# Stage A of an attention and expert kernel: VectorE takes the norm of the next tile behind the softmax subtraction instead of ahead of it

**Profile.** One profiled execution on the slowest core, in us unless ns is written; L12 is line 12 of the kernel. 1 busy time (PEld: TensorE's weight loads), 2 busy tenths in 40 slices (PEclk: granted clock), 3 DMA queues, 4 the chain that ended last, 5 costly groups with the idle time before them and its releaser, 6 DMA issues.

```text
span 867.2 us, 22217 instructions
## 1 busy us (share of the span) xinstructions
PE 779.4 (90%) x6030; PEld 640.5 (74%) x6031; DVE 592.3 (68%) x2018; ACT 470.7 (54%) x1410; POOL 487.0 (56%) x692
## 2 busy tenths in 40 slices
PE   4899999999999999734999999999999999999995
PEld 2566666666666666523998998999899898888894
DVE  2578888888888888651565666666566566477886
ACT  2678888888888888622444444444444443233331
POOL 0126666666666666563555555555555556666766
PEclk9999999999999999955999999999999999999998
DMA  6345555555555555846644444444344443577885
GB/s 198 99 121 171 170 169 169 169 169 169 169 169 169 170 172 159 261 169 196 192 131 129 123 130 127 121 133 128 121 129 132 121 128 102 182 250 242 261 254 175
DMA packets 101890, 142.02 MB, mean 164 GB/s; under 512 B 16171, under 2 KB 83043, under 8 KB 101219
## 3 DMA queue, kind: packets, MB, share of 16 engines
q1 hardware_dynamic: 87523, 101.71, 39.7%
q0 software_dynamic: 14336, 39.94, 13.0%
HBM read 86.73 MB, written 58.82 MB: 168 GB/s over the span
## 4 chain that ended last, share of the span: by engine, by line
PE 40%; DMA 5%; issue 3%; DVE 3%; POOL 2%; SPq 1%; POOLq 0%; DVEq 0%; ACT 0%
PE bank L1196 9%; PE bank L1204 8%; PE bank L1218 6%; PE bank L1220 6%; PE bank L1211 4%; PE bank L1229 4%; DMA got<-yt_d 3%; DVE acc L1394 2%; DMA x2t<-xn2t_d 1%; PE bank L1267 1%; PE bank L1247 1%; POOL scaled L1330 1%; PE bank L1258 1%; PE bank L1254 1%; DMA xg<-xs_d 1%
## 5 line engine op out<-in xcount | busy, mean ns | idle before, releaser
L1319 POOL DMA_INDIRECT yt_d<-yo,name_i x160 | 158.0, 988 | 29.2 <-issue 20.2
L723 POOL DMA_INDIRECT xs_d<-rgu,sloti x128 | 127.5, 996 | 41.5 <-issue 31.9
L1364 DVE TENSOR_TENSOR h<-bank,gated 128x176 f32<-128x176 f32 x160 | 54.6, 341 | 90.9 <-ACT gated L1282 90.9
L1196 PE MATMUL bank<-down_w,rdt 128*128 x320 | 97.6, 387 | 18.4 <-issue 17.3
L1204 PEld LDWEIGHTS bank<-ht,rd_w 88*128 88x128 f32 x640 | 97.0, 192 | 8.4 <-issue 0.3
L1278 ACT ACTIVATE rdt<-bank 128x128 f32<-128x128 f32 x160 | 44.4, 278 | 103.4 <-PE bank L1204 103.4
L1282 ACT ACTIVATE gated<-bank 128x176 f32<-128x176 f32 x160 | 50.8, 318 | 89.2 <-PE bank L1220 88.6
L1204 PE MATMUL bank<-ht,rd_w 88*128 88x128 f32 x640 | 98.0, 275 | 0.0
L1317 POOL TENSOR_TENSOR fence<-ones 128x1 f32<-128x1 f32 x160 | 29.7, 185 | 120.2 <-DVE name_i L1354 119.9
L1353 DVE COPY yo<-bank 128x256 f32<-128x256 f32 x160 | 67.3, 420 | 24.5 <-PE bank L1196 24.5
L1359 DVE COPY ht<-bank 88x256 f32<-88x256 f32 x160 | 67.3, 421 | 22.5 <-PE bank L1211 13.4
(11 more groups left out here) (163 smaller groups left out, 1930.2 us busy)
## 6 DMA issues: line engine op xcount, KB each, us to landing
xg<-xs_d SPq DMA_DIRECT2D x160, 128.5 KB, 2.1
got<-yt_d SPq DMA_DIRECT2D x32, 512.0 KB, 4.2
raw<-in_raw SPq DMA_DIRECT2D x32, 496.0 KB
v<-v SPq DMA_DIRECT2D x128, 34.0 KB, 2.0
xs_d<-in_spare SPq DMA_DIRECT2D x4, 1028.0 KB, 7.0
xin<-in_x SPq DMA_DIRECT2D x32, 128.0 KB
ctxt<-in_ctxt SPq DMA_DIRECT2D x32, 128.0 KB
xres<-in_x SPq DMA_DIRECT2D x32, 128.0 KB
```

The source lines that it names most:

```text
L723: nc.gpsimd.indirect_dma_start(xs_d, bass.IndirectOffsetOnAxis(sloti[:, b, k:k + 1], 0), rgu[:, b, k, :], None)\
L1196: nc.tensor.matmul(y_ps[b], rdt[:, b, :], weight(down_w, DOWN), start=True, stop=True)\
L1319: nc.gpsimd.indirect_dma_start(yt_d, bass.IndirectOffsetOnAxis(name_i[:, b, :], 0), yo[:, b, :], None)\
```

**Starting point.**

- median of 3 runs: 867.18 us
- profiled execution: 868.9 us
- its span, first to last instruction: 867.2 us
- mean granted TensorE clock: 0.971
- TensorE matmul: 779.4 us busy, 90%
- TensorE weight load: 640.5 us, 74%
- VectorE: 592.3 us, 68%
- ScalarE: 470.7 us, 54%
- GpSimd: 487.0 us, 56%

**Task.**

```
xn1 = layernorm(x)
q = rms_norm(xn1 @ wq.T + bq) * gq;  k = rms_norm(ctx @ wk.T + bk) * gk;  v = ctx @ wv.T + bv
p = softmax(q . k / sqrt(16))                  # per sequence of 64 keys and per head
x1 = x + (p @ v) @ wo.T + bo
xn2 = layernorm(x1)
rg, ru = xn2 @ Rg.T, xn2 @ Ru.T;  scores = softmax(xn2 @ gate.T);  top 4 of 32 experts
expert e: (silu(rg @ Ug.T @ Cg.T) * (ru @ Uu.T @ Cu.T)) @ Rd.T @ Ud.T @ Cd.T
out = x1 + sum over the 4 experts of weight * expert + shared expert
```

**Patch.** In VectorE's list of a step, `norm1` moves from its place between `k_bias` and `soft_max` to the place between `soft` and `k_norm`. Nothing else is changed: every instruction, operand and semaphore stays.

```diff
                         norm1_stats(s, ph)
                         norm1_mean(s, ph)
                         k_bias(s, ph)
-                        norm1(s, ph)
                         soft_max(s, ph)
                         mean_square(s, ph)
                         o_norm(s, ph)
                         soft(s, ph)
+                        norm1(s, ph)
                         k_norm(s, ph)
                         gate_top(s, ph)
                         if not live(s - 4, TILES):
```

**Estimate beforehand.** Prediction: a ring of VectorE and GpSimd with the norm in it bounds stage A; raw weights bind next. -3.3 us in 22 steps plus 0.4 at the start gives -2.9: 864.3 us, range 858.0 to 869.0 (own range 861.0 to 865.4).

**Outcome.** The kernel now needs 1.0% less time.

The changed kernel takes 858.55 us (median of 6 runs, 854.91 to 861.87) against 867.49 us (6 runs, 867.01 to 869.14) beside it. The ratio is 0.9895, with a 95% interval of 0.9873 to 0.9917: 8.9 us faster. A later set on one chip gave 858.26 against 867.55, 0.9898 (0.9883 to 0.9914). The forecast was 864.3 in a range of 858.0 to 869.0. The range holds the time and the sign is right, but the gain is three times the 2.9 us forecast, and 858.55 lies beside the 858.2 of rival B.

A forecast was written before the change was run, and what follows sets the result against it.

The forecast's parts named there:

- rival B: Stage A: TensorE alone bounds, T at most 4.19 us; 858.2 us; chance 0.13 including times up to 861.0; sign: L551 unwaiting.
- The bound: Stage A's steady steps: VectorE and GpSimd in a ring with the norm, not TensorE, set 10.74 us a step.
- their ring: Stage A: VectorE and GpSimd, maximum to rqk to second norm to kb; without the norm 10.22 us in the slower kind.
- D: Rival: VectorE and GpSimd still set stage A's step, 10.52 us with 0.3 us wait; 862.8 us, within the forecast's 0.46.
- early step: Stage A step taken as TensorE held up by nothing: L532 at 8.35 us, whole step 10.31 us.
- The time freed: Ahead of L532 in stage A: all 0.43 us a step come free if nothing else is late.
- The new place's cover: Norm behind the subtraction, before the next turn of xn1: costs nothing, covered by 0.3 us.
- The start: Step 2: the norm's 0.40 us stands in VectorE's gapless queue to bo, which TensorE awaits; +0.4 us.
- what is late next: Down's product (L551) in stage A: raw weights become the bound, step 10.59 us, -3.3 us over 22 steps.
- T: Flight of the raw weights' load (496 KB) before L551: 4.40 and 4.54 us by kind of step, mean 4.47.
- The rule of the page: Skill's DMA fit, 2.0 us plus bytes over 436 GB/s: raw some 3.2 us, load hidden; set aside for measured 4.40 and 4.85.
- C: Rival, slower: xres load and first scatter delay raw in stage A, T = 4.85, step 10.97 us; 872.7 us, chance 0.14.

The follow-up runs named there:

- experiment 1: Changed kernel with the norm right behind the maximum of the scores, ahead of the mean square and on: 867.35 us, ratio 0.9985 of the kernel before.
- experiment 2: Changed kernel with the norm behind on and ahead of the subtraction: 858.76 us, ratio 0.9892 of the kernel before.
- experiment 3: Changed kernel plus a VectorE instruction of the norm's size, result unused, at the norm's old place: 861.62 us, ratio 0.9919 of the kernel before.
- experiment 5: Kernel before, norm at its old place, with raw's load issued ahead of the wait and store of xn2t: 866.82 us, ratio 0.9977.
- experiment 6: Changed kernel with the norm still further back, behind the router's maximum: 884.83 us, ratio 1.0164 of the kernel before.
- experiment 7: Changed kernel with raw's load issued late, behind the next xin and ctxt: 903.43 us, ratio 1.0385 of the kernel before.
- experiment 4: Changed kernel with raw's load issued ahead of the wait and store of xn2t: 858.35 us, ratio 0.9871 of the kernel before.
- experiment 10: Changed kernel with raw's load early, the early-load kernel run again beside the changed kernel: 856.66 us, ratio 0.9884 of the kernel before.

**Why the prediction was right, and where its size was wrong.**

*The bound* was named rightly: VectorE and GpSimd with the norm in their ring, not TensorE. Experiments 1, 2 and 3 show it by moving only that work, and 5 by taking raw out of the kernel before without touching the steady steps. D, a ring still binding without the norm, did not come: the second kind's maximum starts 0.07 us behind the scores. It also starts 0.01 us behind kb's end (212.33), so little slack is left there.

But the early step of the earlier trace rows was misread as one "in which TensorE is held up by nothing". Its weight load of L532 waits for on just as that of the changed kernel does:

```profile
67.97 0.42 DVE L863 TENSOR_TENSOR on<-bank,rsum 128x256 f32<-128x256 f32 x1
...
68.45 0.20 PEld L532 LDWEIGHTS bank<-ident,on 128*128 128x128 f32 x2 [0.27 <-DVE on L863]
```

The first kind before, said to show no wait, has 0.52 us of it on the weight load. So 8.35 and 10.31 us are the times of a step whose maximum starts as soon as the scores are there. They forecast the changed kernel well, because the change brings that about. That they are TensorE's own best is not shown: no run made on ready earlier than that.

*The time freed* was right: 0.43 us a step at TensorE's best of 10.31 us. Measured are 226.70 / 22 = 10.30 us, 0.43 us less than 10.74. That it fits so exactly is partly chance: the steady steps are 10.22 and 10.32, on average 10.27 us, and a few longer ones, those at 102.66 and 133.87 with a wait for raw among them (10.54 and 10.51), make up for it.

*The new place's cover* was put at 0.3 us and is 0.58. The subtraction starts 1.87 us behind the maximum's start and the norm ends 3.40 behind it, where 3.6 was forecast. Experiment 6 shows what lies behind the cover.

*The start* was put at +0.4 us and measured 0.27 (9.29 to 9.56). The seven steps behind it, which the prediction left alone, came out 1.8 us shorter (74.36 instead of 76.18 us to 102.66 and 103.56). Raw was waited for less in them: four times before, up to 0.72 us, and twice in the changed kernel, up to 0.53. The first inputs landed later by 0.7 us. Both vary from one execution to another.

*The failed step* is "what is late next": that the raw weights become the bound, with T = 4.47 and a step of 10.59. It gave -3.3 us where -9.54 was measured. By the prediction's own list it was wrong here: in the steady steps L551 shows no wait, which was the sign of B. That the range holds the time is luck as far as this step goes: the forecast's own part of it was 861.0 to 865.4, and the range was drawn down to 858.0 only to take in B. Three readings went into T, and none was a flight in a steady step. The 4.85 and 4.40 us were taken where TensorE had waited. A wait is seen only when the flight is long, so they are the long end of a quantity that experiment 7 shows to spread from 3.34 to 5.10 us. The 4.41 us was a bound from above with no wait behind it, and I took the value at the bound; experiment 5 shows L551 at the same 0.19 us behind L443 with raw ready for long, so that number was set by TensorE's own order and said of raw only that it was there by then. The fall of the DMA's share to 6% at 4.23 us was the end of all transfers together, also a bound from above. In the steady steps of the changed kernel raw is there within 4.11 to 4.25 us, in most within 4.16, which meets B's condition of 4.19; one step has a flight of 4.42 (129.88 to 134.30), and waits. B and the times next to it were given a chance of 0.13; the rows, which bounded T only from above, left it more.

*The rule of the page.* The Trainium skill's fit (DMA: Bandwidth & Descriptors, Anatomy of one DMA) is made for transfers on GpSimd's path; this load is issued by SP. By it raw is estimated at some 3.2 us, which would have led to B. The shortest flight measured in experiment 7 is 3.34 us and the mean 3.92, so the estimate is nearer to the floor of this load than to its typical value.

*C* fell with the same step: xres issued 3.1 us behind raw did not delay it past TensorE's need.

*Behind stage A* the profiled executions lose 0.84 us of the gain. It can be placed by the matmuls of L1204 in the experts' stage, first and last:

```profile
L1204 PE MATMUL bank<-ht,rd_w x640: 272/275/315, 401.3 to 726.5; 88*128 88x128 f32 x160
```

and in the kernel before:

```profile
L1204 PE MATMUL bank<-ht,rd_w x640: 272/275/421, 411.8 to 738.2; 88*128 88x128 f32 x160
```

From the last turn of xn1 to the first L1204 it is 71.9 us against 72.0, the experts' stage 325.2 against 326.4, and the last stage 131.1 against 129.0. So the drain costs nothing more, and the last stage 2.1 us, in code that the change does not touch. It varies just so where the code is the same: experiments 4 and 10 are one kernel, their last turns come at 326.72 and 326.84, and their spans are 856.5 and 853.3, of which the last stage is 131.7 and 129.4. In it TensorE waits for x2t's transfers and for sh. The waits of the changed kernel, from 735 us on (for what; us in total, times, longest):

```profile
PE bank L1267 <- DMA x2t<-xn2t_d: 4.0, 5, 1.4
PE bank L1247 <- DVE sh L1379: 2.8, 6, 0.9
```

and of experiment 4 from 733 us on:

```profile
PE bank L1267 <- DMA x2t<-xn2t_d: 2.1, 5, 0.6
PE bank L1247 <- DVE sh L1379: 6.1, 8, 1.5
```

That is 6.8 and 8.2 us; over the same stretches it is 5.4 us before and 6.3 in experiment 10. The waits go with the length of the last stage (5.4, 6.3, 6.8 and 8.2 us beside 129.0, 129.4, 131.1 and 131.7), so the last stage alone spreads over 2.7 us, where the changed kernel's runs spread over 7; what makes those waits long in one execution and short in another was not tried.

**What to carry to other kernels.**

An instruction that nobody needs soon, and that waits for another engine, should not stand ahead of one whose result goes round a ring of engines. Move it behind the last link of the ring, and no further than its own reader allows: here it had 0.58 us of cover, and 1.3 us further back it cost 0.8 us a step.

When the question is whether a transfer becomes the next bound, waits of the past show only its long flights, and a use without a wait shows only an upper bound. Load it late on purpose and read the flight in every step.

**What the runs showed of the hardware that was not expected.**

The flight of one and the same load (496 KB, 128 rows, one core) varied from 3.34 to 5.10 us from step to step of a regular loop. At 3.34 us it moves about 150 GB/s, with other transfers beside it.

In the drain behind stage A, TensorE's granted clock fell at different places in two executions of one kernel. These are the same 3 us, 15 to 18 us behind the last turn of xn1, in experiment 4 (columns as in the earlier trace rows):

```profile
341.72:344.72 3.00, 3.00 (x55) 2.20 (x44) 2.23 (x4) 0.64 (x5) 2.19 (x3) 1.00 0.98 337
```

and in experiment 10:

```profile
341.81:344.81 3.00, 3.00 (x49) 2.11 (x39) 1.23 (x1) 0.65 (x5) 2.18 (x3) 0.52 1.20 390
```

TensorE had been at 1.00 up to there in both, and shown busy for 1.4 of the 3 us just ahead. At 2.4 GHz it ran 55 matmuls in them, at 1.2 GHz for nearly all of them 49. It is not the loss that it seems: the execution whose clock fell earlier had it back earlier too, and reached its first L1204 1.3 us sooner behind the last turn (71.5 against 72.8 us).
